# Two additions of GpSimd held back for VectorE's passes, in the second phase of a binary residual block on eight cores

## The chip, the cores and the metric

The kernel runs on 8 NeuronCores of one Trainium2 chip. Each core has a matrix engine (TensorE, PE in the profile), VectorE (DVE), ScalarE (ACT), GpSimd (POOL) and SyncE (SP), which issues most DMAs. The metric is the device time in microseconds of the slowest core.

## What is computed

The reference takes 32 images of 256 channels of 28 x 28 pixels and runs two binary convolutions, each with a batch norm over all images, a residual addition and a two-slope "maxout":

```
a1  = binary_activation(x)
out = batchnorm(conv3x3(a1, binarize_weight(w1))) + x
x1  = pos1 * relu(out) - neg1 * relu(-out)
a2  = binary_activation(x1)
out = batchnorm(conv3x3(a2, binarize_weight(w2))) + x1
out = pos2 * relu(out) - neg2 * relu(-out)
```

The forward value of `binary_activation` is a sign, and so is that of `binarize_weight` up to one scale and offset for each output channel.

## The kernel before, in words

Every core computes the first convolution of all 32 images in full, for all 256 channels (two halves of 128 partitions, "lower" o = 0 and "upper" o = 1). For the second convolution a core computes only its own 32 output channels, and packs four images into 128 partitions; such a group of four is a quad here, and there are 8.

The change lies in the second phase, a loop over m = 0 to 43 that every engine runs in its own program order. It handles image m as follows.

- TensorE, `finish_spread(m, 0)` and `finish_spread(m, 1)` (lines 518 to 529, matmuls at L466), puts the batch norm's position terms of each half into PSUM. For the upper half it first adds x itself with an fp32 identity product, `finish_input(m)` (L515), except for every fourth image (m = 1, 5, 9, 13, ...), for which GpSimd adds both halves.
- VectorE, `normalize(m, 0)` and `normalize(m, 1)` (L945), makes `late` = conv x scale + PSUM.
- GpSimd, `add_input(m)`, adds x to the lower half (L1159), and for every fourth image to the upper half as well (L1163).
- ScalarE, `signs2(m)` (L706, L708), takes two signs of each half, one with either slope.
- VectorE, `larger_sign(m)` (L951), three iterations later, takes the larger of the two and so makes image m's input to the second convolution.

Around this, with M = 6 + 4g for quad g and step 0 to 3 for iteration M to M + 3: VectorE makes the core's own channels' maxout of quad g with two passes at step 0, `own_branch(g)` (L957) and `own_maxout(g)` (L961); at step 1 it copies quad g's channel sums out of PSUM (`copy_channel_sums2`, L972, "vert"); at step 2 it copies quad g - 1's second convolution out of PSUM (L966), and at step 3 takes its statistics (L989). GpSimd turns the sums of quad g into a box sum: at step 2 (behind `add_input(M + 2)`) "hor" (L1147) and "sums" (L1148), at step 3 (behind both additions of image M + 3) "box" (L1151). TensorE adds the box sum into quad g's product with `spread2(g)` (L554) in iteration M + 5, between the two halves of image M + 5. The second convolution itself (L543) and its channel sums (L452) are cut into pieces and lie between the halves in TensorE's order.

Three waits matter here. VectorE's copy and TensorE's spread both wait for the box sum of the quad before, and TensorE's loop has the spread ahead of the upper half:

```
def copy_channel_sums2(g):
    dve.wait_ge(box_ready, QUADS + g)
def spread2(g, halves=(0, 1)):
    pe.wait_ge(box_ready, QUADS + g + 1)
if step == 1 and 0 <= g - 1 < QUADS:
    spread2(g - 1, (0, 1) if g - 1 < QUADS - 1 else (1,))
if m < IMAGES:
    finish_spread(m, 1)
```

SyncE's queue loads image m + 3 half by half into the slot of image m, each half behind the addition that freed it (`x_added`, `upper_added`), then moves image m's own channels (`own_moved`, L366), for which `own_branch` waits. All of this is one queue in program order.

Of the kernel before, what the change touches and what calls it, by code (L numbers as in the profile page):

```python
# [24 lines left out]
QUAD = 128 // OWN  # L25
QUADS = IMAGES // QUAD
# [18 lines left out]
START = 6  # L45
# [28 lines left out]
def binary_resnet_block(nc, x, w1, w2, params, ident16, rows16, const32, out):  # L74
# [5 lines left out]
    with ctx:  # L80
# [3 lines left out]
        def sem(name):  # L84
            return ctx.enter_context(nc.semaphore(name))
# [87 lines left out]
        def x1(g):  # L173
            return conv[:, QUAD * g + 1, :, :].rearrange("p o f -> p (o f)").bitcast(fp32)

        def spare(g, k):
            return conv[:, QUAD * g + 2 + k, :, :].rearrange("p o f -> p (o f)").bitcast(fp32)

        def inner(n):
            whole = q[:, n % Q_SLOTS, 0:HALVES * PLANE].rearrange("p (h a b) -> p h a b", h=HALVES, b=PAD_COLS)  # L180
            return whole[:, :, 1:SIDE + 1, COL0:COL0 + SIDE]
# [106 lines left out]
        q2_ready = sem("q2_ready")  # L288
# [6 lines left out]
        x1_ready = sem("x1_ready")  # L295
# [505 lines left out]
        def _(dve):  # L801
# [136 lines left out]
            def normalize(m, o):  # L938
                slot = m % V_SLOTS
                dve.wait_ge(fin_term, 2 * m + o + 1)  # L940
                if m >= V_SLOTS and o == 0:
                    old = m - V_SLOTS
                    dve.wait_ge(signs_done, old + 1)
                    dve.wait_ge(own_moved[old % QUAD], 16 * (old // QUAD + 1))
                stt(late[:, slot, o, :].rearrange("p (r c) -> p r c", r=2),  # L945
                    conv[:, m, o, :].rearrange("p (r c) -> p r c", r=2), scale[:, o:o + 1], prod[:, o, :, 0:TILE],
                    ALU.mult, ALU.add).then_inc(fin_used, 1)

            def larger_sign(m):
                dve.wait_ge(signs_done, m + 1)  # L950
                tt(inner(m), inner(m), other_sign[:, m % 2, :].rearrange("p (o r c) -> p o r c", o=HALVES, c=SIDE),  # L951
                   ALU.max).then_inc(q2_ready, 1)

            def own_branch(g):
                for j in range(QUAD):
                    dve.wait_ge(own_moved[j], 16 * (g + 1))
                ts(spare(g, 0), x1(g), 0.0, own_bend, ALU.max, ALU.mult).then_inc(straight_ready, 1)  # L957

            def own_maxout(g):
                dve.wait_ge(straight_ready, g + 1)  # L960
                stt(x1(g), x1(g), own_neg, spare(g, 0), ALU.mult, ALU.add).then_inc(x1_ready, 1)  # L961

            def copy_z2(g):
                dve.wait_ge(z2_done, g + 1)
                for r in range(2):
                    last = copy(z2(g)[:, TILE * r:TILE * r + TILE], z2_bank(g, r)[:, 0:TILE])  # L966
                last.then_inc(z2_copied, 1)

            def copy_channel_sums2(g):
                dve.wait_ge(chan_done, QUADS + g + 1)  # L970
                dve.wait_ge(box_ready, QUADS + g)
                copy(vert[:, 0:BAND], term[:, 0, 0:BAND]).then_inc(chan_copied, 1)  # L972
# [95 lines left out]
            rows(fboxval, ftapval, D_of[1], early=True)  # L1068
            for m in range(IMAGES + 3 * QUAD):
                g, step = (m - START) // QUAD, (m - START) % QUAD  # L1070
                if 0 <= m - 3 < IMAGES:
                    larger_sign(m - 3)
                if m < IMAGES:
                    normalize(m, 0)
                if step == 0 and 0 <= g < QUADS:
                    own_branch(g)
                if step == 1 and 0 <= g < QUADS:
                    copy_channel_sums2(g)
                    if g == QUADS - 1:
                        last_box_sums()  # L1080
                if step == 2 and 0 <= g - 1 < QUADS - 1:
                    copy_z2(g - 1)
                if m < IMAGES:
                    normalize(m, 1)
                if step == 0 and 0 <= g < QUADS:
                    own_maxout(g)
                if step == 3 and 0 <= g - 1 < QUADS:
                    statistics2(g - 1)
            norm_coefficients2()
            ts(diagonal, ident32, scale2, None, ALU.mult).then_inc(diagonal_ready, 1)  # L1090
            for k in range(QUADS + AHEAD):
                if k < len(ON_VECTOR):
                    g = ON_VECTOR[k]
# [3 lines left out]
                if k >= AHEAD:  # L1097
                    g = k - AHEAD
# [6 lines left out]
        def _(pool):  # L1105
# [49 lines left out]
            def add_input(m):  # L1155
                slot = m % V_SLOTS
                pool.wait_ge(half_loaded[0][m % X_SLOTS], 16 * (m // X_SLOTS + 1))
                pool.wait_ge(fin_used, 2 * m + 1)
                tt(late[:, slot, 0, :], late[:, slot, 0, :], xs[:, m % X_SLOTS, 0, :], ALU.add).then_inc(x_added, 1)  # L1159
                if upper_by_pool(m):  # L1160
                    pool.wait_ge(half_loaded[1][m % X_SLOTS], 16 * (m // X_SLOTS + 1))
                    pool.wait_ge(fin_used, 2 * m + 2)
                    tt(late[:, slot, 1, :], late[:, slot, 1, :], xs[:, m % X_SLOTS, 1, :], ALU.add).then_inc(upper_added, 1)  # L1163
# [13 lines left out]
            for m in range(IMAGES + 3 * QUAD):  # L1177
                g, step = (m - START) // QUAD, (m - START) % QUAD
# [80 lines left out]
```

## Time and profile before

| | us |
|---|---|
| median of 3 runs | 452.75 (452.35 to 453.96) |
| the profiled execution | 453.17 |
| its span on the slowest core (core 4) | 451.4 |
| spans of the 8 cores | 447.5 to 451.4 |
| busy on the slowest core: DVE, PE, ACT, POOL | 405.3, 380.7, 341.3, 164.7 |
| second phase, from the first L945 to the last | 269.9 to 411.1 |

Times in rows are microseconds from the start of the span, on core 4 where nothing else is said. An instruction's time in the timeline runs from its dispatch, so time in which it stood ready but was held up is inside its duration, not in the idle time ahead of it. TensorE's granted clock is given as a share of 2.4 GHz: 0.50 is 1.2 GHz.

### The profile page before, as it was taken

How to read it: one execution, taken by the hardware profiler on the slowest of the kernel's cores; microseconds unless marked ns; L12 is line 12 of the kernel's file. 1: busy time of each engine (PE TensorE's matmuls, PEld its weight loads, DVE VectorE, ACT ScalarE, POOL GpSimd, SP SyncE). 2: the span in 40 equal slices, each digit the busy share in tenths (PEclk: the TensorE clock that was granted, in tenths of full speed). 3: DMA queues.
4: the chain of work that ended last, by engine and by line, in shares of the span. 5: the costliest groups of instructions: out<-in, count | busy, mean ns of one | idle time of the engine just before them, and what ended most of it. 6: DMA issues, size and time to landing. Idle time of an engine off the chain costs nothing.

```text
span 451.4 us, 8393 instructions; the slowest of 8 cores (447.5 to 451.4 us)
## 1 busy us (share of the span) xinstructions
PE 380.7 (84%) x3281; PEld 189.4 (42%) x3281; DVE 405.3 (90%) x622; ACT 341.3 (76%) x430; POOL 164.7 (36%) x145
## 2 busy tenths in 40 slices
PE   0299799999999999999999547799879989797962
PEld 0154354555555555555545212244434434343531
DVE  4679999989899898998989976899999999999586
ACT  1988778878788788887856538887979779796055
POOL 7003015240030401204021008558768577595022
PEclk9999899999999999999999855699998999997987
DMA  7976332332423423321060007786665766740006
GB/s 203 339 226 219 110 106 86 130 111 104 144 96 120 144 81 134 134 84 70 13 203 0 0 1 203 222 233 186 204 197 166 239 176 192 209 124 19 3 36 249
DMA packets 18279, 62.22 MB, mean 138 GB/s; under 512 B 2624, under 2 KB 3008, under 8 KB 18112
## 3 DMA queue, kind: packets, MB, share of 16 engines
q1 hardware_dynamic: 17664, 61.45, 43.2%
q8 instruction: 26, 0.43, 0.4%
q10 hardware_dynamic: 576, 0.24, 0.2%
q14 instruction: 13, 0.11, 0.1%
HBM read 55.26 MB, written 3.21 MB: 130 GB/s over the span
## 4 chain that ended last, share of the span: by engine, by line
PE 51%; DVE 24%; POOL 10%; issue 8%; ACT 3%; DMA 3%; SPq 1%; DVEq 0%; POOLq 0%; ACTq 0%
PE prod L500 37%; DVE late L945 6%; DVE q L951 3%; PE term L466 3%; PE prod L515 3%; DMA xs<-x 3%; DVE conv L961 3%; POOL late L1159 2%; PE prod L543 2%; POOL late L1163 2%; POOL hor L1147 2%; DVE late L900 1%; DVE late L915 1%; PE prod L452 1%; POOL box L1151 1%
## 5 line engine op out<-in xcount | busy, mean ns | idle before, releaser
L500 PE MATMUL prod<-q,w1t 128*128 128x392 f16 (+3 forms) x1152 | 204.4, 331 | 0.7 <-ACT w1t L728 0.6
L500 PEld LDWEIGHTS prod<-q,w1t 128*128 128x128 f16 x1152 | 107.4, 98 | 84.9 <-issue 14.1
L706 ACT ACTIVATE q<-late,small 128x784 f16<-128x784 f32 x64 | 66.2, 1035 | 24.0 <-DVE q L951 22.3
L1159 POOL TENSOR_TENSOR late<-late,xs 128x784 f32<-128x784 f32 x32 | 59.8, 1868 | 57.5 <-DVE late L945 56.5
L674 ACT ACTIVATE late<-prod 128x784 int16<-128x784 f32 x64 | 52.6, 823 | 27.8 <-PE prod L500 27.8
L1140 POOL TENSOR_TENSOR vert<-sums 128x420 f16<-128x420 f16 x8 | 7.3, 908 | 177.4 <-ACT sums L686 177.4
L945 DVE SCALAR_TENSOR_TENSOR late<-conv,small,prod 128x784 f32<-128x784 int16 x64 | 64.4, 1020 | 8.0 <-PE prod L466 7.9
L908 DVE TENSOR_TENSOR conv<-conv,late 128x1568 int16<-128x1568 int16 x64 | 66.7, 1042 | 0.1
L915 DVE SCALAR_TENSOR_TENSOR late<-conv,term 128x784 f32<-128x784 int16 x60 | 58.0, 966 | 9.5 <-PE term L466 7.9
L708 ACT ACTIVATE w1t<-late,small 128x784 f16<-128x784 f32 x64 | 65.7, 1027 | 0.0
L900 DVE SCALAR_TENSOR_TENSOR late<-late,prod 128x784 int16<-128x784 int16 x64 | 61.8, 966 | 3.6 <-ACT late L674 3.5
L679 ACT ACTIVATE late<-late 128x784 f32<-128x784 f32 x64 | 54.4, 850 | 3.7 <-DVE late L915 3.7
L642 ACT ACTIVATE q<-xs,small 128x1568 f16<-128x1568 f32 x32 | 54.0, 1687 | 0.7 <-DMA xs<-x 0.7
L515 PE MATMUL prod<-xs,c 128*128 128x392 f32 x96 | 45.0, 599 | 4.5 <-DVE late L945 4.5
L543 PE MATMUL prod<-q,w2t 128*32 128x378 f16 (+3 forms) x792 | 40.9, 347 | 3.2 <-DVE conv L966 3.2
L951 DVE TENSOR_TENSOR q<-q,w1t 128x1568 f16<-128x1568 f16 x32 | 41.4, 1294 | 0.7 <-ACT w1t L708 0.7
L674 ACT ACTIVATE conv<-prod 128x784 int16<-128x784 f32 x32 | 26.4, 824 | 15.8 <-PE prod L500 15.8
L466 PE MATMUL prod<-box,place 64*128 64x392 f16 x136 | 24.2, 368 | 12.0 <-DVE late L945 10.4
L900 DVE SCALAR_TENSOR_TENSOR conv<-conv,prod 128x784 int16<-128x784 int16 x32 | 30.9, 967 | 0.1
L515 PEld LDWEIGHTS prod<-xs,c 128*128 128x128 f32 x96 | 18.9, 218 | 21.3 <-DVE late L945 9.3
L543 PEld LDWEIGHTS prod<-q,w2t 128*32 128x32 f16 x792 | 20.0, 101 | 18.2 <-issue 6.4
L466 PE MATMUL term<-box,place 64*128 64x392 f16 x120 | 20.6, 339 | 3.8 <-DVE late L915 3.8
(164 smaller groups left out, 379.0 us busy)
## 6 DMA issues: line engine op xcount, KB each, us to landing
xs<-x SPq DMA_DIRECT2D x32, 784.0 KB, 4.5
xs<-x SPq DMA_DIRECT2D x64, 392.0 KB, 4.4
conv<-late SPq DMA_DIRECT2D x32, 98.0 KB, 3.8
out<-conv SPq DMA_DIRECT2D x8, 392.0 KB, 2.5
conv<-w SPq DMA_DIRECT2D x6, 384.0 KB, 8.5
conv<-w SPq DMA_DIRECT2D x1, 1152.0 KB, 17.7
c<-const ACTq DMA_DIRECT2D x1, 128.0 KB, 10.1
masks<-rows SPq DMA_DIRECT2D x1, 98.0 KB, 17.3
```

The source lines that it names most:

```text
L466: last = nc.tensor.matmul(bank[:, r, 0:TILE], place[part, n % QUAD, o, :], box[part, n // QUAD, :], start=start, stop=True)
L500: last = nc.tensor.matmul(prod[:, i, r, 0:TILE].rearrange(rc, c=SIDE)[:, part[0], part[1]], w1c[:, GROUP_CHUNKS * i + c, :], window(n, h, ...
L515: nc.tensor.matmul(prod[:, 1, r, 0:TILE], ident32, xs[:, m % X_SLOTS, 1, TILE * r:TILE * r + TILE], start=True, stop=False)
L543: last = nc.tensor.matmul(z2_bank(g, r)[OWN * j:OWN * j + OWN, 0:TILE].rearrange(rc, c=SIDE)[:, part[0], part[1]], w2t[:, h, tap, :], wind ...
L674: nc.scalar.activation(to.rearrange("p (r c) -> p r c", r=2), prod[:, i, :, 0:TILE], ACT.Copy, scale=1.0 / PACK).then_inc(upper_ready, 1)
L706: nc.scalar.activation(inner(m)[:, o, :, :], late[:, slot, o, :].rearrange(rc, c=SIDE), ACT.Sign, bias=bias_sign[:, o:o + 1], scale=scale_ ...
L708: last = nc.scalar.activation(other_sign[:, m % 2, o * PIX:(o + 1) * PIX], late[:, slot, o, :], ACT.Sign, bias=bias_sign[:, o:o + 1], scal ...
L900: stt(to.rearrange("p (r c) -> p r c", r=2), up.rearrange("p (r c) -> p r c", r=2), -PACK, prod[:, i, :, 0:TILE], ALU.mult, ALU.add).then_ ...
L908: tt(whole, whole, hl[:, n % 2, i - 1, :, :].rearrange("p o f -> p (o f)"), ALU.add).then_inc(ready, 1)
L915: stt(z[:, o, :].rearrange("p (r c) -> p r c", r=2), conv[:, n, o, :].rearrange("p (r c) -> p r c", r=2), 1.0, bank[:, :, 0:TILE], ALU.mul ...
L945: stt(late[:, slot, o, :].rearrange("p (r c) -> p r c", r=2), conv[:, m, o, :].rearrange("p (r c) -> p r c", r=2), scale[:, o:o + 1], prod ...
L1159: tt(late[:, slot, 0, :], late[:, slot, 0, :], xs[:, m % X_SLOTS, 0, :], ALU.add).then_inc(x_added, 1)
```

## The change

In VectorE's loop the larger sign of image M - 3 moves between the two passes over the own channels, and these go ahead of both normalizations of image M. On GpSimd, the lower addition of image m (from 2 on) waits for the larger sign of image m - 2, which VectorE makes in its iteration m + 1. Where the iteration m + 1 is a step 0 (m = 5, 9, 13, ..., 29) it waits for `own_maxout` of that iteration as well. Nothing is added or removed but waits.

```
             for m in range(IMAGES + 3 * QUAD):
                 g, step = (m - START) // QUAD, (m - START) % QUAD
+                if step == 0 and 0 <= g < QUADS:
+                    own_branch(g)
                 if 0 <= m - 3 < IMAGES:
                     larger_sign(m - 3)
+                if step == 0 and 0 <= g < QUADS:
+                    own_maxout(g)
                 if m < IMAGES:
                     normalize(m, 0)
-                if step == 0 and 0 <= g < QUADS:
-                    own_branch(g)
...
                 if m < IMAGES:
                     normalize(m, 1)
-                if step == 0 and 0 <= g < QUADS:
-                    own_maxout(g)
...
                 pool.wait_ge(fin_used, 2 * m + 1)
+                if m >= 2:
+                    pool.wait_ge(q2_ready, m - 1)
+                if m + 1 >= START and (m + 1 - START) % QUAD == 0:
+                    pool.wait_ge(x1_ready, (m + 1 - START) // QUAD + 1)
                 tt(late[:, slot, 0, :], late[:, slot, 0, :], xs[:, m % X_SLOTS, 0, :], ALU.add).then_inc(x_added, 1)
```

VectorE before, from the larger sign that opens an iteration of step 0 to the end of the next iteration:

```order
L951 TENSOR_TENSOR q<-q,w1t 128x2x28x28 [waits signs_done]
L945 SCALAR_TENSOR_TENSOR late<-conv,small,prod 128x784 [waits own_moved2,signs_done,fin_term]
L957 TENSOR_SCALAR conv<-conv,small 128x784 [waits own_moved2,own_moved3,own_moved1,own_moved0]
L945 SCALAR_TENSOR_TENSOR late<-conv,small,prod 128x784 [waits fin_term]
L961 SCALAR_TENSOR_TENSOR conv<-conv,prm 128x784 [waits straight_ready]
L951 TENSOR_TENSOR q<-q,w1t 128x2x28x28 [waits signs_done]
L945 SCALAR_TENSOR_TENSOR late<-conv,small,prod 128x784 [waits own_moved3,signs_done,fin_term]
L972 CAST vert<-term 128x420 [waits box_ready,chan_done]
L945 SCALAR_TENSOR_TENSOR late<-conv,small,prod 128x784 [waits fin_term]
```

The same two iterations with the change:

```order
L957 TENSOR_SCALAR conv<-conv,small 128x784 [waits own_moved2,own_moved3,own_moved1,own_moved0]
L951 TENSOR_TENSOR q<-q,w1t 128x2x28x28 [waits signs_done]
L961 SCALAR_TENSOR_TENSOR conv<-conv,prm 128x784 [waits straight_ready]
L945 SCALAR_TENSOR_TENSOR late<-conv,small,prod 128x784 [waits own_moved2,signs_done,fin_term]
L945 SCALAR_TENSOR_TENSOR late<-conv,small,prod 128x784 [waits fin_term]
L951 TENSOR_TENSOR q<-q,w1t 128x2x28x28 [waits signs_done]
L945 SCALAR_TENSOR_TENSOR late<-conv,small,prod 128x784 [waits own_moved3,signs_done,fin_term]
L972 CAST vert<-term 128x420 [waits box_ready,chan_done]
L945 SCALAR_TENSOR_TENSOR late<-conv,small,prod 128x784 [waits fin_term]
```

The two passes (L957, L961) now stand around the sign, and both normalizations (L945) come behind them; the rest of the quad stands as it did.

GpSimd with the change, from "hor" and "sums" of a quad to its box sum and the next quad's first addition (the additions, L1159 and L1163 before, are L1164 and L1168 here):

```order
L1147 TENSOR_TENSOR hor<-vert 128x392
L1148 TENSOR_TENSOR sums<-vert,masks 128x392
L1164 TENSOR_TENSOR late<-late,xs 128x784 [waits q2_ready,fin_used,x1_ready,half_loaded00,pool_step]
L1168 TENSOR_TENSOR late<-late,xs 128x784 [waits fin_used,half_loaded10]
L1151 TENSOR_TENSOR box<-hor,sums 128x392
L1164 TENSOR_TENSOR late<-late,xs 128x784 [waits fin_used,q2_ready,half_loaded01,box_ready]
```

GpSimd's instructions stand in the order of before; `q2_ready` and `x1_ready` are new among the waits, and the box sum is behind the addition that has both. The orders of TensorE, ScalarE and SyncE are unchanged.

## Rows read from the trace of the kernel before

**Rows 1.** Windows view: 20 us of the second phase; busy time by engine.
```profile
core 4: us, PE busy (x) PEld busy (x) DVE busy (x) ACT busy (x) POOL busy (x), PEclk, DMA share, GB/s
360.00:380.00 20.00, 17.46 (x256) 8.13 (x252) 20.00 (x21) 16.80 (x18) 15.10 (x10) 1.00 0.69 196
```

**Rows 2.** Timeline, VectorE around an iteration of step 0: start, duration, what.
```profile
362.59 1.02 DVE L989 BATCH_NORM_STATS2 zst<-conv 128x6 f32<-128x392 f32 x2
363.54 1.55 DVE L951 TENSOR_TENSOR q<-q,w1t 128x1568 f16<-128x1568 f16 x1
...
365.95 1.29 DVE L957 TENSOR_SCALAR conv<-conv,small 128x784 f32<-128x784 f32 x1
367.16 1.02 DVE L945 SCALAR_TENSOR_TENSOR late<-conv,small,prod 128x784 f32<-128x784 int16 x1
368.10 2.68 DVE L961 SCALAR_TENSOR_TENSOR conv<-conv,prm 128x784 f32<-128x784 f32 x1
370.70 0.96 DVE L951 TENSOR_TENSOR q<-q,w1t 128x1568 f16<-128x1568 f16 x1
```

**Rows 3.** Timeline, GpSimd in the same stretch.
```profile
362.39 1.86 POOL L1159 TENSOR_TENSOR late<-late,xs 128x784 f32<-128x784 f32 x1
364.22 2.60 POOL L1163 TENSOR_TENSOR late<-late,xs 128x784 f32<-128x784 f32 x1
366.78 1.25 POOL L1151 TENSOR_TENSOR box<-hor,sums 128x392 f16<-128x392 f16 x1
368.11 1.84 POOL L1159 TENSOR_TENSOR late<-late,xs 128x784 f32<-128x784 f32 x1
```

**Rows 4.** View by source line, whole run: duration in ns, least, median, most.
```profile
L957 DVE TENSOR_SCALAR conv<-conv,small x8: 624/1288/1294, 293.0 to 417.3; 128x784 f32<-128x784 f32 x8
L961 DVE SCALAR_TENSOR_TENSOR conv<-conv,prm x8: 1033/2680/2694, 295.3 to 417.9; 128x784 f32<-128x784 f32 x8
L1151 POOL TENSOR_TENSOR box<-hor,sums x15: 922/1536/1549, 44.8 to 414.0; 128x392 f16<-128x392 f16 x15
L1147 POOL TENSOR_TENSOR hor<-vert x15: 837/839/1587, 43.0 to 411.6; 128x392 f16<-128x392 f16 x15
L1148 POOL TENSOR_TENSOR sums<-vert,masks x15: 860/866/876, 43.8 to 413.1; 128x392 f16<-128x392 f16 x15
```

**Rows 5.** Timeline, TensorE around a spread of the box sum (L554), with idle time before.
```profile
357.14 0.34 PE L466 MATMUL prod<-box,place 64*128 64x392 f16 x2
...
360.25 0.34 PE L466 MATMUL prod<-box,place 64*128 64x392 f16 x2
...
368.08 0.34 PE L554 MATMUL prod<-box,place 64*128 64x392 f16 x2 [0.75 <-POOL box L1151]
...
369.87 0.34 PE L466 MATMUL prod<-box,place 64*128 64x392 f16 x2
...
372.67 0.34 PE L466 MATMUL prod<-box,place 64*128 64x392 f16 x2 [1.39 <-DVE late L945]
...
374.15 1.55 PE L515 MATMUL prod<-xs,c 128*128 128x392 f32 x4 [0.39 <-DVE late L945]
375.64 0.34 PE L466 MATMUL prod<-box,place 64*128 64x392 f16 x2
```

**Rows 6.** Timeline, VectorE: image 6's larger sign, own maxouts of quads 1 and 6.
```profile
303.29 2.01 DVE L951 TENSOR_TENSOR q<-q,w1t 128x1568 f16<-128x1568 f16 x1
...
312.62 2.68 DVE L961 SCALAR_TENSOR_TENSOR conv<-conv,prm 128x784 f32<-128x784 f32 x1
...
405.10 2.68 DVE L961 SCALAR_TENSOR_TENSOR conv<-conv,prm 128x784 f32<-128x784 f32 x1
```

**Rows 7.** TensorE, end of the phase: timeline of core 4, then core 5, clock of core 4.
```profile
407.14 3.12 PE L543 MATMUL prod<-q,w2t 128*32 128x392 f16 x72
413.44 5.93 PE L543 MATMUL prod<-q,w2t 128*32 128x392 f16 x72 [3.18 <-DVE conv L966]
419.15 2.42 PE L452 MATMUL term<-q,sel 128*32 128x420 f16 x48
...
411.47 4.36 PE L543 MATMUL prod<-q,w2t 128*32 128x392 f16 x72 [3.19 <-DVE conv L966]
...
414.00:418.00 4.00, 4.00 (x56) 1.92 (x52) 3.31 (x6) 2.36 (x3) 1.55 (x1) 0.50 0.00 0
```

**Rows 8.** View by source line: the loads of x (L332), issue to landing.
```profile
DMA to landing us min/median/max: 3.0/4.4/8.9
```

## The prediction

> **What bounds the kernel now.** I read the windows first, then the second phase's timeline engine by engine, then the durations by source line, and last TensorE at the phase's end. The change touches the second phase alone. There VectorE has no idle time: 20.00 of 20 us [rows 1]. But part of that is no work. The addition of image M - 1 on GpSimd runs until 364.25; VectorE's sign, dispatched at 363.54, ends at 365.09, 0.84 after it, and GpSimd's next addition, dispatched at 364.22, takes 2.60 [rows 2, 3]. So the two take turns, whole instructions at a time. The same is seen in own_branch, 1.29 where 0.62 is the least, and own_maxout, 2.68 where 1.03 is the least [rows 2, 4]: it starts at 368.10 with an addition and ends 0.83 after that addition's end at 369.95. The normalization in between (1.02 at 367.16, during the box sum) isn't held up: it reads one operand from PSUM. On these three passes VectorE loses 0.59 + 0.67 + 1.65 = 2.9 us in each quad, where 0.96 is a free sign. The period of a quad is (405.10 - 312.62) / 5 = **18.50 us** [rows 6]. TensorE works 17.46 of 20 us [rows 1], so 16.15 of these 18.50, and it waits only 0.75 for the box sum [rows 5].
>
> **The change part by part.** *What it takes away* is most of those 2.9 us: the additions now start behind the sign and run beside normalizations.
>
> *What it adds* is a chain. The addition of image M - 1 started in iteration M - 1; now it waits for own_maxout in iteration M. Queued behind it on GpSimd are the upper addition of that image, the box sum, and the addition of image M. For the box sum wait VectorE's copy of the channel sums and TensorE's box spread, and in TensorE's order the upper half of image M + 1 stands behind that spread. I walk one quad with t = 0 at the end of own_maxout; instructions back to back follow each other 0.08 sooner than their durations (362.59 + 1.02 against 363.54 [rows 2]).
>
> - Lower addition: starts about 0.15 after its releaser (an estimate between the 0.05 from box sum to spread in [rows 3, 5] and 0.3), takes 1.86 [rows 3]: ends at 2.0.
> - VectorE makes two normalizations, 2 x 0.94, and stands ready with the sign of M - 2 at 1.9, ahead of the upper addition. The sign holds the ports 0.84, to 2.85. The upper addition ends 1.73 after a sign it stood behind (365.09 to 366.82 [rows 2, 3]): 4.6. If the addition comes first, the same four pieces end 0.1 later.
> - Box sum, 0.92 alone [rows 4]: **5.45**. Before, it ended at 368.03 [rows 3], before own_maxout had got the ports.
> - TensorE: box spread, input product, spread. From the box's end at 368.03 to the spread at 369.87 is 1.84, and its 0.34 [rows 3, 5] makes the upper normalization of M + 1 start at 7.65. VectorE has then waited, first for the box and then for TensorE, some 3.4 us since 3.8, when it had finished that image's lower half.
> - From there TensorE sets the pace. Upper spread of M + 1 to that of M + 2: 375.64 - 369.87 less the waits of 1.39 and 0.39, so 4.0; to that of M + 3: 360.25 - 357.14 = 3.1 [rows 5]. The upper normalization of M + 3 starts at 14.75; with it (0.94) and the statistics (0.95) VectorE reaches own_branch at 16.65.
> - The addition of M + 2 waits for the sign of M. That ends at 11.65 + 0.94 + 0.96 = 13.55, so addition, hor (0.84) and sums (0.86) [rows 4] end at 17.2. Own_branch stands behind the sums and needs 0.36 more, then sign 0.88 and maxout 0.95: **19.4**.
>
> So a quad goes from 18.5 to 19.4 with TensorE at full clock: 5 x 0.9 = **+4.5 us** between the maxouts of quads 1 and 6.
>
> *Head.* The first maxout has no box sum behind it, so the phase's start gains. Image 6's sign, at 303.29 with 2.01 before [rows 6], starts at about 304.0: image 8's upper half is now loaded behind the upper addition of image 5, at 296.6, lands 4.4 later [rows 8], and product, spread and normalization follow. From there VectorE has sign, two normalizations, branch, sign and maxout, 5.0, and waits 1.8 (0.3 for a spread, 1.5 for hor and sums): 310.8, against 312.62 + 2.68 = 315.3: **-4.5**.
>
> *Tail.* Before, the last channel sums end at 421.57, 13.8 after the maxout of quad 6 [rows 6, 7]. Now TensorE has its first 72 matmuls (3.12 [rows 7]) behind the box at 7.55 + 3.1 = 10.7, the next 72 to 13.8 at full clock, and the sums' second half waits for the sign of image 31, which now stands behind own_branch and thus behind a DMA of image 31's channels: addition from 9.6 to 11.5, landing 2 to 4 later, branch and sign 1.4, half of 2.4 for the sums: 16.1 to 18.1, say 17.3: **+3.5**. Together +3.5 us, if the clock holds.
>
> *The clock.* TensorE reaches the box spread at 14.4 + 7.1 = 21.5, so 2.1 into the next quad (7.1 is from 360.25 to 368.08 less 0.75 [rows 5]), and waits there until 5.5: **3.4 us without a matmul in each quad**, where it was 0.75. The nearest row is the tail: TensorE waits 3.18, and 72 matmuls that took 3.12 at 2.4 GHz take 5.93, with the granted clock at 0.50, 1.2 GHz [rows 7]. There are eight such rows, one a core, from 4.36 (core 5 [rows 7]) to 5.93, mean 4.95: 1.2 to 2.8 us lost, 1.83 on average. Behind the wait of 1.39 the next input product still takes 1.55 [rows 5]. As 9 us of TensorE's work lie on the path behind the box, I take the loss whole: in five quads 5 x 1.83 = **+9.2**, and in the sixth, where the tail waits for a DMA anyway, 0.3. The ends are nothing and 5 x 2.8 = 14.
>
> The Trainium skill (TensorE: Matmul & The Clock Gate, section "HAM oscillation") describes a kernel whose matrix engine falls back to the low clock at each round's wait. Here the trace shows one such fall a core, behind the one long wait that the phase has.
>
> The sum is 4.5 - 4.5 + 3.5 + 9.2 + 0.3 = +13.0. The profiled execution took 453.17 for a span of 451.4, so 466.2 would come of it; the median shown is 0.4 lower: **465.5 us**.
>
> **The rivals.**
>
> *The ports were all of it (faster).* If the box sum ended before TensorE asks for it, 2.1 after own_maxout, no one would wait for it, and the 2.9 us saved would be real down to TensorE's own 16.15 a quad: 5 x 2.35 = 11.8, the head's 4.5, and about 1 back in the tail: 437.5 us. For it speaks that VectorE is full and loses 2.9 to the ports [rows 1, 2]. Against it, that additions and box alone last 1.86 + 1.73 + 0.9 behind the gate. It decides whether the box sum ends by 2.1 or at 5.45. The Trainium skill (SBUF: State Buffer, "Summary: rules for kernel authors") has the later of two such instructions block fully, and advises to schedule whichever is off the critical path. By the first half of that rule this rival holds, and rows 2 and 3 agree with it (2.68 against 1.03); its second half speaks against this change, as GpSimd's chain is on the path here.
>
> *The chain without the clock.* The wait comes, but the clock stays up, or falls mostly within the wait: +3.5, 456.3 us. For it, TensorE is fully busy on both sides of the wait; against it, eight cores of eight.
>
> *One wait for another.* The upper addition, hor, sums and box aren't gated, so part of the blocking stays, and what goes is returned as a wait for the box: the quad stays at 18.5, 452 to 453 us. The period would have to come out 0.9 shorter than walked.
>
> *The loads come late too.* Image M + 2's upper half is loaded behind the upper addition, from 4.6; TensorE wants it at 9.7. It lands after 4.4, at most 8.9 [rows 8]. With landings of 6, one us more a quad: 471 us.
>
> **How the numbers follow.** The forecast with its clock gets 0.58, the late loads on top 0.05, the chain without the clock 0.15, one wait for another 0.09, the ports 0.13. A measurement of this kernel tells about 0.5% from no change, 2.3 us. Slower by more: 0.58 + 0.05 + 0.15 = 0.78; within: 0.09; faster by more: 0.13. The forecast's own range goes from a loss of 1.2 (462.5) to 2.8 (470.5) in a quad. The range of 8 in 10 leaves out the ports and what lies beyond the late loads: from 455, just under the chain without the clock, to 473.
>
> **What would show it.** In the changed kernel's timeline own_maxout should take about 1.0 instead of 2.7, and the sign before it under 1.0. VectorE should idle ahead of L972 and of the next normalization, released by the box sum and by TensorE; TensorE should idle 3 us or more ahead of L554 in six quads, released by the box sum; and the input product behind it should take well over its 1.55 [rows 5] with the granted clock at 0.50. The maxouts should follow each other by 21 us, 19.4 at full clock. The prediction is wrong if L554 waits under 2 us, if the clock stays at 1.00 behind those waits, or if VectorE stays without idle time.

## The result: 469.81 us against 453.02, and the profile after

The changed kernel takes 469.81 us (median of 4 runs, 468.88 to 470.68), the kernel before in the same series 453.02 (4 runs, 452.35 to 453.96): a ratio of **1.0377 [1.0356, 1.0398]**, 16.8 us slower. The profiled execution took 469.42 us with a span of 467.6 on core 0, the slowest (464.4 to 467.6 over the eight); it stands 16.2 above the span of before. Rows of the changed kernel are from core 0.

Windows of the second phase, the second of them the 20 us that answer to [rows 1], the last three around one box sum; columns as in [rows 1].
```profile
300.00:410.00 110.00, 90.82 (x1113) 40.68 (x1114) 79.96 (x94) 81.99 (x86) 63.80 (x41) 0.89 0.62 179
360.00:380.00 20.00, 18.68 (x222) 8.12 (x222) 15.26 (x19) 13.85 (x16) 10.27 (x8) 0.84 0.57 162
335.00:339.00 4.00, 0.68 (x14) 0.13 (x6) 2.53 (x3) 2.65 (x3) 4.00 (x3) 1.00 0.35 100
339.00:343.00 4.00, 3.78 (x16) 1.53 (x20) 0.69 (x2) 4.00 (x6) 2.01 (x2) 0.58 0.91 240
343.00:347.00 4.00, 4.00 (x56) 1.83 (x52) 3.92 (x6) 3.12 (x5) 1.85 (x1) 1.00 0.68 212
```

VectorE, which had no idle time in its 20 us, now idles 30 of 110 us. In the 20 us TensorE shows more busy time than before (18.68 against 17.46) but fewer matmuls (222 against 256), at a mean granted clock of 0.84: at the low clock each takes longer. The last three rows show one turn: TensorE almost idle for 4 us while GpSimd is busy throughout, then 4 us busy at 0.58, then 1.00 again.

Timeline, VectorE of the changed kernel around the own channels' passes of one quad.
```profile
331.81 0.96 DVE L951 TENSOR_TENSOR q<-q,w1t 128x1568 f16<-128x1568 f16 x1
332.69 1.02 DVE L961 SCALAR_TENSOR_TENSOR conv<-conv,prm 128x784 f32<-128x784 f32 x1
333.64 1.96 DVE L945 SCALAR_TENSOR_TENSOR late<-conv,small,prod 128x784 f32<-128x784 int16 x2
335.52 1.06 DVE L951 TENSOR_TENSOR q<-q,w1t 128x1568 f16<-128x1568 f16 x1
...
339.27 0.60 DVE L972 CAST vert<-term 128x420 f16<-128x420 f32 x1 [1.74 <-POOL box L1151]
342.90 1.03 DVE L945 SCALAR_TENSOR_TENSOR late<-conv,small,prod 128x784 f32<-128x784 int16 x1 [3.04 <-PE prod L466]
```

The maxout is no longer blocked: it (L961) takes 1.02 where it took 2.68 [rows 2], and so it is in all eight quads, as the view by source line has it (least, median, most in ns, to be read beside [rows 4]):
```profile
L961 DVE SCALAR_TENSOR_TENSOR conv<-conv,prm x8: 1021/1024/1029, 292.0 to 436.5; 128x784 f32<-128x784 f32 x8
```
What VectorE saved, and more, it stands idle for: 1.74 ahead of the copy and 3.04 ahead of the next upper normalization. The maxouts of quads 1 to 6 start at 311.73, 332.69, 353.60, 375.82, 396.80 and 417.78: a period of (417.78 - 311.73) / 5 = 21.21, where it was 18.50.

Timeline, GpSimd of the changed kernel, and below it TensorE, in the same quad.
```profile
333.89 1.86 POOL L1164 TENSOR_TENSOR late<-late,xs 128x784 f32<-128x784 f32 x1 [2.43 <-DVE conv L961]
335.70 2.58 POOL L1168 TENSOR_TENSOR late<-late,xs 128x784 f32<-128x784 f32 x1
338.25 0.92 POOL L1151 TENSOR_TENSOR box<-hor,sums 128x392 f16<-128x392 f16 x1
```
```profile
335.34 0.34 PE L466 MATMUL prod<-box,place 64*128 64x392 f16 x2
339.22 0.50 PE L554 MATMUL term<-box,place 64*128 64x392 f16 x1 [3.55 <-POOL box L1151]
...
339.66 2.92 PE L515 MATMUL prod<-xs,c 128*128 128x392 f32 x4
342.52 0.34 PE L466 MATMUL prod<-box,place 64*128 64x392 f16 x2
```

GpSimd waits 2.43 us for the maxout and then runs three instructions in a row; TensorE, ready at 335.67, has to wait for the third. The input product behind that wait takes 2.92 where it takes 1.55 at full clock [rows 5].

The list of TensorE's waits, whole run: total, times, longest.
```profile
PE prod L554 <- POOL box L1151: 14.0, 4, 3.6
PE term L554 <- POOL box L1151: 7.1, 2, 3.5
```

Six waits with 21.1 us together, about 3.5 each, where one took 0.75 [rows 5].

### The profile page after: what moved, and what is told of

Same layout as the page of the kernel before. It is cut to its first block, busy times and chain, and to the rows that moved or that the text cites. A ratio compares the mean times of both kernels' runs of the same rounds, so it can differ in the third digit from the quotient of the medians.

```text
span 467.6 us, 8406 instructions; the slowest of 8 cores (464.4 to 467.6 us)
## 1 busy us (share of the span) xinstructions
PE 385.8 (83%) x3281; PEld 191.4 (41%) x3281; DVE 386.9 (83%) x622; ACT 342.8 (73%) x430; POOL 157.9 (34%) x145
## 4 chain that ended last, share of the span: by engine, by line
PE 50%; DVE 17%; DMA 9%; issue 9%; POOL 8%; ACT 5%; SPq 1%; DVEq 0%; POOLq 0%
PE prod L500 36%; DMA conv<-late 5%; PE prod L515 4%; POOL late L1164 4%; PE term L466 3%; DMA conv<-w 3%; POOL late L1168 2%; DVE q L951 2%; PE term L543 2%; PE prod L543 2%; DVE conv L961 2%; DVE conv L957 1%; DVE late L915 1%; DVE late L900 1%; PE prod L452 1%
## 5 line engine op out<-in xcount | busy, mean ns | idle before, releaser
L945 DVE SCALAR_TENSOR_TENSOR late<-conv,small,prod 128x784 f32<-128x784 int16 x64 | 64.7, 1026 | 29.4 <-PE prod L466 29.0
L1164 POOL TENSOR_TENSOR late<-late,xs 128x784 f32<-128x784 f32 x32 | 59.5, 1859 | 83.3 <-DVE q L951 46.6
L515 PE MATMUL prod<-xs,c 128*128 128x392 f32 x96 | 49.6, 651 | 6.5 <-DVE late L945 4.8
L543 PE MATMUL prod<-q,w2t 128*32 128x378 f16 (+3 forms) x792 | 38.8, 334 | 0.0
L951 DVE TENSOR_TENSOR q<-q,w1t 128x1568 f16<-128x1568 f16 x32 | 34.1, 1065 | 1.4 <-ACT w1t L708 1.4
L515 PEld LDWEIGHTS prod<-xs,c 128*128 128x128 f32 x96 | 20.4, 235 | 23.7 <-issue 11.2
```

The lines of the kernel that those rows point to most:

```text
L515: nc.tensor.matmul(prod[:, 1, r, 0:TILE], ident32, xs[:, m % X_SLOTS, 1, TILE * r:TILE * r + TILE], start=True, stop=False)
L543: last = nc.tensor.matmul(z2_bank(g, r)[OWN * j:OWN * j + OWN, 0:TILE].rearrange(rc, c=SIDE)[:, part[0], part[1]], w2t[:, h, tap, :], wind ...
```

## The experiments

Twelve kernels, each against the kernel before on the same chip. The theory: with the additions gated, the chain addition, upper addition, box sum ends late, TensorE waits for it, and its clock falls behind that wait. The rivals are that the new order of VectorE alone costs the time (through the ports, the access to SBUF for which a pass of VectorE and one of GpSimd took turns in [rows 2, 3]), that the waits cost it without the clock, or that something behind the box sum would bound the quad anyway.

| kernel | us (median) | ratio to before | period of a quad |
|---|---|---|---|
| the change | 469.81 | 1.0377 [1.0356, 1.0398] | 21.21 |
| order without the two waits | 457.24 | 1.0121 [1.0085, 1.0158] | 19.44 |
| larger-sign wait without the order | 455.39 | 1.0052 [1.0034, 1.0069] | 19.25 |
| no wait for the maxout | 465.50 | 1.0294 [1.0269, 1.0319] | 20.65 |
| waits at every fourth image only | 463.01 | 1.0226 [1.0210, 1.0242] | 20.57 |
| wait at the other three only | 463.57 | 1.0234 [1.0211, 1.0257] | 20.44 |
| filler ahead of the spread | 459.37 | 1.0158 [1.0136, 1.0180] | 19.55 |
| upper additions on TensorE | 451.65 | 0.9983 [0.9969, 0.9996] | 18.73 |
| box sum early | 466.25 | 1.0308 [1.0283, 1.0332] | 20.91 |
| ... and four slots | 455.79 | 1.0066 [1.0043, 1.0090] | 18.93 |
| ... and own passes a step later | 451.86 | 0.9984 [0.9969, 0.9999] | 18.37 |
| ... and the maxout two steps later | 452.39 | 0.9981 [0.9963, 1.0000] | 18.31 |
| before, box early and four slots | 452.37 | 0.9994 [0.9976, 1.0012] | 18.81 |

The period is the distance of the maxouts of quads 1 and 6, over five, on the core that the profile shows.

**The parts of the change by themselves.** First the order of VectorE alone: both waits of GpSimd taken out of the changed kernel.

```diff
-                if m >= 2:
-                    pool.wait_ge(q2_ready, m - 1)
-                if m + 1 >= START and (m + 1 - START) % QUAD == 0:
-                    pool.wait_ge(x1_ready, (m + 1 - START) // QUAD + 1)
```

> The change without its two waits on GpSimd: only VectorE's order is new. Theory: no chain, so TensorE's wait ahead of L554 is 1 us or less, and the passes are blocked by the ports about as before; 450 to 456. Rival (the new order itself is what costs): 460 or more.

It took 457.24, 5.0 us above before (452.26) and one us over the upper end of what was expected. Two rows of its timeline, GpSimd's upper addition and VectorE's sign:
```profile
368.01 2.15 POOL L1163 TENSOR_TENSOR late<-late,xs 128x784 f32<-128x784 f32 x1
```
```profile
368.39 2.60 DVE L951 TENSOR_TENSOR q<-q,w1t 128x1568 f16<-128x1568 f16 x1
370.92 1.70 DVE L961 SCALAR_TENSOR_TENSOR conv<-conv,prm 128x784 f32<-128x784 f32 x1
```

The sign between the two passes now meets the upper addition, is held up by 1.64, and the maxout behind it by 0.7: the blocking has moved from the maxout to the sign, and both normalizations stand behind it. So the order is no gain without the waits.

Then the waits without the order: the larger-sign wait put into the kernel before.

```diff
                 pool.wait_ge(fin_used, 2 * m + 1)
+                if m >= 2:
+                    pool.wait_ge(q2_ready, m - 1)
```

> The kernel before with the wait for the larger sign on GpSimd alone, VectorE's order as it was. Theory (the gate makes the box sum late, whatever VectorE's order): the box sum ends about 6 us after the larger sign that opens an iteration of step 0, TensorE waits 2 us or more ahead of L554 with the low clock behind it, 459 to 468. Rival (it takes the new order to make the loss): 455 or less.

455.39, 2.8 us above before (452.59 there), under the expected range and just above its rival's 455. The wait for the box sum is there, 2.0 to 2.5 us in each quad, but what follows it differs. Two quads of TensorE's timeline in this kernel:
```profile
352.98 0.34 PE L554 MATMUL prod<-box,place 64*128 64x392 f16 x1 [2.46 <-POOL box L1151]
...
353.25 1.91 PE L515 MATMUL prod<-xs,c 128*128 128x392 f32 x4
...
355.52 2.06 PE L543 MATMUL prod<-q,w2t 128*32 128x392 f16 x24
...
372.82 0.34 PE L554 MATMUL prod<-box,place 64*128 64x392 f16 x2 [2.46 <-POOL box L1151]
373.09 1.58 PE L515 MATMUL prod<-xs,c 128*128 128x392 f32 x4
...
374.88 1.13 PE L543 MATMUL term<-q,w2t 128*32 128x392 f16 x24
```

Two waits of 2.46 us: behind one the matmuls run at half speed (24 of them in 2.06), behind the other at full speed (1.13). The maxouts follow each other by 18.3 us in two of the five quads and by 19.8 to 19.9 in three. So the waits without the order cost nothing in a quad while the clock holds (18.3 against 18.50), and 1.5 more where it falls. The order and this wait cost 5.0 and 2.8 alone. Together, without the maxout's wait, they cost 13.2 (the next kernel, 465.50 against 452.26), and with it 16.8: the sum of parts is no forecast here.

Which of the waits makes the chain? Three kernels take them apart. The maxout's wait taken out of the changed kernel (`x1_ready`):

```diff
-                if m + 1 >= START and (m + 1 - START) % QUAD == 0:
-                    pool.wait_ge(x1_ready, (m + 1 - START) // QUAD + 1)
```

> The change without the wait for the own maxout (x1_ready); the wait for the larger sign stays. Theory: VectorE has the maxout dispatched right behind the sign, before the addition can start, so the addition stands behind it all the same and nothing changes: 468 to 471.5. If that wait holds the additions by itself, about 0.9 us a quad come back: 464 to 466.

465.50, 4.3 us less than the change. That is under the expected range and inside the 464 to 466 of the other case, though the mechanism of the first was seen:
```profile
352.68 1.02 DVE L961 SCALAR_TENSOR_TENSOR conv<-conv,prm 128x784 f32<-128x784 f32 x1
```
```profile
352.92 2.50 POOL L1162 TENSOR_TENSOR late<-late,xs 128x784 f32<-128x784 f32 x1 [1.48 <-DVE q L951]
```

The addition is dispatched during the maxout, waits for it at the ports (2.50 instead of 1.86), and ends 1.72 after it, where with the wait it ended 2.04 after it (333.71 to 335.75 above). TensorE still waits 3.2 for the box sum. In four of its five quads the change takes 20.9 to 21.0, here all take 20.55 to 20.70: that is the 0.3 of the hand-over. The remaining quad of the change takes 22.2 for another reason (the clock, below). So the other case's time came out, but not by its 0.9 a quad: the five quads give back 5 x (21.21 - 20.65) = 2.8, about half of it by the hand-over.

Both waits kept, but only at the images whose upper half GpSimd adds; and the larger-sign wait kept at the three others only:

```diff
-                if m >= 2:
+                if m >= 2 and upper_by_pool(m):
```

> The change with its waits on GpSimd kept for every fourth image alone, the one whose additions stand ahead of the box sum; the other additions start as before. Theory (this one gate makes the chain): TensorE waits 3 us or more ahead of L554, the clock falls behind it, and the time stays at 463 to 471. Rival (the loss is spread over all gates): 460 or less, with a wait under 2 us.

```diff
-                if m >= 2:
+                if m >= 2 and not upper_by_pool(m):
...
-                if m + 1 >= START and (m + 1 - START) % QUAD == 0:
-                    pool.wait_ge(x1_ready, (m + 1 - START) // QUAD + 1)
```

> The change with its wait for the larger sign kept for the other three images and none for every fourth one. Theory: the box sum ends about 2.4 after the own maxout, when TensorE comes to ask for it, so it waits under 1.5 us and the clock stays up; VectorE's passes are blocked by the ungated additions again; 455 to 461. Rival (the loss is spread over all gates): 464 or more.

The first took 463.01, at the lower end of what was expected, with six waits of 3.1 to 4.2 for the box sum: the waits at every fourth image, one in four, make the chain. The second took 463.57 and not the expected 455 to 461, just under its rival's 464. There TensorE does not wait for the box sum at all, but the addition runs into the own passes again (sign 2.61, maxout 2.63), and TensorE waits for VectorE instead:
```profile
356.54 0.34 PE L466 MATMUL prod<-box,place 64*128 64x392 f16 x2 [1.63 <-DVE late L945]
...
357.52 2.67 PE L515 MATMUL prod<-xs,c 128*128 128x392 f32 x4 [0.48 <-DVE late L945]
```

The input product takes 2.67: the clock fell behind 1.63 + 0.48 us of waits. My expectation had no clock term there. So the wait at every fourth image is enough for the chain, but it is not true that the other three cost nothing: with the new order, which costs 5.0 by itself, they bring as much by another way. How much of that is the clock's no run separates.

**The clock by itself.** Matmuls into columns of PSUM that nothing reads (added work of 2.48 us, no result of it used) fill the wait ahead of the spread, 44 of them a quad.

```diff
+                if step == 1 and 1 <= g < QUADS - 1:
+                    pe.wait_ge(fin_used, 2 * m)
+                    for _ in range(FILL):
+                        nc.tensor.matmul(prod[:, 1, 0, TILE:512], ident, c16[:, 0:512 - TILE], start=True, stop=True,
+                                         skip_group_check=True)
                 if step == 1 and 0 <= g - 1 < QUADS:
                     spread2(g - 1, (0, 1) if g - 1 < QUADS - 1 else (1,))
```

> The change with 44 matmuls more on TensorE (identity by constants into unused PSUM columns) in each of six quads, ahead of the box spread, where it waits 3.5 us; they add work that nobody uses. Theory (of the loss, 1.8 us a quad is the low clock behind that wait): the input product behind L554 takes 1.6 instead of 2.9, the maxouts come 19.2 to 19.8 apart instead of 21.2, and the time is 459 to 463. Rival (the chain alone makes the loss, the low clock lies beside other waits): 468 or more.

459.37, as expected. TensorE of this kernel (its lines stand one further, those of VectorE and GpSimd six further):
```profile
353.37 2.48 PE L603 MATMUL prod<-c 128*128 128x120 f16 x44
356.95 0.34 PE L555 MATMUL prod<-box,place 64*128 64x392 f16 x1 [1.09 <-POOL box L1157]
...
357.22 1.58 PE L516 MATMUL prod<-xs,c 128*128 128x392 f32 x4
```

The spread still waits for the box sum, at the same place in the quad; the product behind it takes 1.58, and the granted clock from 300 to 410 is 1.00 (it was 0.89). The change without its clock falls is 459.4 - 452.3 = 7.1 us slower than before, and the falls cost the rest, **about 10 us**: 16.8 - 7.1 = 9.7 with each kernel against before in its own series, 469.8 - 459.4 = 10.4 between the two medians. Work was added, and the kernel got faster.

**Is it GpSimd's chain?** The upper additions of every fourth image given to TensorE's input product, as for the other images:

```diff
-            return (m - START) % QUAD == QUAD - 1
+            return False
```

> The change with the upper additions of every fourth image taken from GpSimd and given to TensorE, as for all other images (one fp32 identity product more in a quad). Theory: the box sum ends 1.8 sooner and the loads no longer wait for an upper addition, so TensorE waits under 1.5 us ahead of L554 and not for xs<-x; TensorE has about 17.7 us of work a quad and bounds it; 447 to 454. Rival (the gates cost by themselves): 460 or more.

451.65, within what was expected, 0.9983 [0.9969, 0.9996] of before: all that the change lost is back. TensorE's timeline there:
```profile
353.34 0.34 PE L554 MATMUL prod<-box,place 64*128 64x392 f16 x1 [1.36 <-POOL box L1151]
...
353.61 1.58 PE L515 MATMUL prod<-xs,c 128*128 128x392 f32 x4
```

With one addition less in the chain the wait is 1.36, the clock holds, and the quad takes 18.73, though TensorE has one input product more in it. The same edit lets the upper half of x be loaded without waiting for an addition, so it does not tell the box sum from that load; the next kernel does.

**What stands behind the box sum.** Here the chain was taken apart the other way: the box sum moved ahead of both additions, right behind "hor" and "sums".

```diff
                 if step and 0 <= g < QUADS - 1:
-                    box_sums(QUADS + g, step - 1)
+                    for part in {1: (0,), 2: (1, 2), 3: ()}[step]:
+                        box_sums(QUADS + g, part)
```

> The change with one thing moved on GpSimd: the box sum of a quad directly behind hor and sums, ahead of the two additions of the next image. Theory (the loss is the box sum queued behind the gated additions): TensorE waits under 1 us ahead of L554, the granted clock stays at 1.00 there, the own maxouts follow each other by 16.5 to 17.5 us instead of 21.2, and the time falls below that of before, to 444 to 449. Rival (the gates cost by themselves, through late signs and late loads): the maxouts stay 19 us or more apart and the time is 460 or more.

This missed: 466.25, not 444 to 449; the maxouts are 20.91 apart, as the rival had it (19 or more). The wait for the box sum is gone from the list, but TensorE waits further on in the quad, for x of image M + 2:
```profile
344.78 1.55 PE L515 MATMUL prod<-xs,c 128*128 128x392 f32 x4 [2.65 <-DMA xs<-x]
...
364.52 2.95 PE L515 MATMUL prod<-xs,c 128*128 128x392 f32 x4 [3.40 <-DMA xs<-x]
```

Six such waits, 18.8 us together. The load goes into the slot that the gated upper addition frees (its end, 340.48, and the load's issue, 340.50), and lands 4.2 later. In the changed kernel the same load was hidden behind the wait for the box sum. So one more slot for x:

```diff
-Q_SLOTS, X_SLOTS, V_SLOTS = 10, 3, 4
+Q_SLOTS, X_SLOTS, V_SLOTS = 10, 4, 4
```

> The kernel with the box sum moved ahead of the two additions, and four slots for x instead of three, so that the load of an image's half no longer waits for the addition three images earlier but four. Theory (with the box sum early, the wait that took its place is the load behind the upper addition): TensorE's waits for xs<-x vanish, the clock stays up, the maxouts come 16.5 to 18 apart, and the time is 444 to 450, below that of before. Rival (another wait stands behind this one, or the gates cost by themselves): 458 or more.

455.79, and not 444 to 450, but under the rival's 458. The waits for x are gone, 10.5 us with them; a third wait takes their place. VectorE, and TensorE behind it:
```profile
367.32 0.63 DVE L957 TENSOR_SCALAR conv<-conv,small 128x784 f32<-128x784 f32 x1 [3.27 <-DMA conv<-late]
```
```profile
368.88 2.29 PE L452 MATMUL term<-q,sel 128*32 128x420 f16 x24 [3.33 <-DVE q L951]
```

`own_branch` is now the first pass of an iteration, with the sign queued behind it, and waits for the own channels' DMA, which starts only behind a gated addition: seven waits, 15.4 us. The passes themselves are free of the ports here (sign 0.99 on average, maxout 1.03). So the own passes one step later, with the maxout's wait moved along:

```diff
-                if step == 0 and 0 <= g < QUADS:
+                if step == 1 and 0 <= g < QUADS:
                     own_branch(g)
...
-                if step == 0 and 0 <= g < QUADS:
+                if step == 1 and 0 <= g < QUADS:
                     own_maxout(g)
...
-                if m + 1 >= START and (m + 1 - START) % QUAD == 0:
-                    pool.wait_ge(x1_ready, (m + 1 - START) // QUAD + 1)
+                if m >= START and (m - START) % QUAD == 0:
+                    pool.wait_ge(x1_ready, (m - START) // QUAD + 1)
```

> The kernel with the early box sum and four slots for x, and both passes over the own channels one iteration later, around the next larger sign; the first addition of the next quad is the one that waits for them. Theory (the third wait is own_branch's, for the DMA of the last image's own channels, 1.5 to 3.3 us a quad, with the sign queued behind it): VectorE no longer waits ahead of L957 and TensorE no longer ahead of L452; the maxouts come 16.5 to 17.5 apart instead of 18.9 and the time is 441 to 447, below that of before. Rival (the gates cost by themselves): 452 or more.

451.86, not 441 to 447. The DMA waits are gone, and the ports are back. VectorE, and TensorE in the same stretch:
```profile
348.31 1.70 DVE L957 TENSOR_SCALAR conv<-conv,small 128x784 f32<-128x784 f32 x1
349.94 2.63 DVE L951 TENSOR_TENSOR q<-q,w1t 128x1568 f16<-128x1568 f16 x1
```
```profile
354.51 0.34 PE L466 MATMUL prod<-box,place 64*128 64x392 f16 x2 [2.09 <-DVE late L945]
...
356.00 2.58 PE L515 MATMUL prod<-xs,c 128*128 128x392 f32 x4 [0.39 <-DVE late L945]
```

From 311 to 405 five maxouts take 5.1 us where before they took 13.4, but six passes of `own_branch` take 10.0 (before 7.7) and twenty signs 25.9 (before 24.7): of 8.3 us saved 3.5 are lost again at the two passes ahead of it, and in this quad TensorE's clock falls besides. The maxout another step later, with its wait:

```diff
-                if step == 1 and 0 <= g < QUADS:
+                if step == 2 and 0 <= g < QUADS:
                     own_maxout(g)
...
-                if m >= START and (m - START) % QUAD == 0:
+                if m > START and (m - START) % QUAD == 1:
```

> As the kernel with the own passes one iteration later, but with the two passes in two iterations: own_branch ahead of one larger sign, own_maxout behind the next one. Theory (what was left there is TensorE's wait of 2.1 us in each quad for a normalization that stands behind both passes and the sign): that wait falls below 1.3, the maxouts come 17.2 to 17.8 apart instead of 18.3, and the time is 445 to 449. Rival (TensorE's and VectorE's turns on the two PSUM banks bound a quad at 18.3 however the passes lie): 451 to 453.

452.39, again not the expected 445 to 449 but what the rival had, 451 to 453 with a quad of 18.3. In every other quad VectorE's sign now waits 3.2 us for ScalarE, in a quad in which GpSimd's addition was held up at the ports (3.19). Why the quad stays at 18.3 in both kernels stays open: what these runs show is that VectorE and TensorE wait for each other in it, and no run tests the reason that the rival gives. As a control, the early box sum and the fourth slot in the kernel before:

> The kernel before, without the gates, with the early box sum and the four slots for x. Theory: neither is a wait on the path there, since VectorE is busy all the time, a third of a quad's blocked time included, so nothing changes: 450 to 454, maxouts 18.3 to 18.7 apart. Rival (it is these two, and not kept-apart ports, that make a faster kernel): 447 or less.

452.37, as expected: these two edits give nothing by themselves. (The period of 18.81 in the table holds one quad of 20.16; the other four take 18.46 to 18.48.) No version is clearly faster than the kernel before: the lowest ratios, 0.9981 to 0.9984, have intervals that end at 0.9996 to 1.0000.

## Why the prediction was right where it was, and where not

The forecast, 465.5 with a range of 455 to 473 and 0.78 for slower, named what happened in the quads: a chain on GpSimd behind the maxout, TensorE's wait for the box sum, and the low clock behind it. (Its own steps, 466.2 less 0.4, give 465.8 and not 465.5.) Its walk of a quad can be laid beside the rows of the quad above (t = 0 at 333.71, the end of its maxout):

| step | predicted | measured |
|---|---|---|
| lower addition ends | 2.0 | 2.04 |
| larger sign ends | 2.85 | 2.87 |
| upper addition ends | 4.6 | 4.57 |
| box sum ends | 5.45 | 5.46 |
| TensorE's wait ahead of L554 | 3.4 | 3.55 |
| upper normalization of M + 1 starts, at full clock | 7.65 | 9.19 - 1.54 = 7.65 |
| maxout ends, at full clock | 19.4 | 20.91 - 1.54 = 19.37 |

(1.54 is 2.92 - 1.55 for the input product and 0.50 - 0.33 for the spread.) That the two additions, the sign and the box sum take the ports in turn was read from [rows 2, 3], and holds to a few hundredths. The sums, with the maxouts and the last channel sums of both kernels:

| term | predicted | measured |
|---|---|---|
| head, to the end of quad 1's maxout | -4.5 | 312.75 - 315.30 = -2.55 |
| five quads, with the clock | 4.5 + 9.2 = 13.7 | 106.05 - 92.48 = 13.57 |
| tail, with the clock | 3.5 + 0.3 = 3.8 | 19.04 - 13.79 = 5.25 |
| together | 13.0 | 16.27 |

**The clock** was sized right in the five quads as a mean: 21.21 - 19.4 = 1.81 a quad, where 1.83 was taken from the eight rows of the tail [rows 7]. That the mean fits so well is in part luck: four quads lose 1.5 to 1.6, one (353.60 to 375.82) 2.8, because there the 24 matmuls behind the product ran low too, 2.06 instead of 1.13. The filler shows it as a cause and not only as a companion: with the wait left and the clock held, the quad takes 19.55, and 19.4 had been walked for full clock. The Trainium skill (TensorE: Matmul & The Clock Gate, "HAM oscillation") describes this pattern, a matrix engine that falls to the low clock at each round's wait; the trace agrees in all six quads, with products of 2.28 to 2.98 us behind waits of 3.4 to 3.6.

One reading ahead of the forecast was incomplete. It found one fall a core before, in the tail, and a full-clock product behind the wait of 1.39. But in one quad on each of the eight cores of the kernel before, the product behind that wait and the next one of 0.39 takes 2.39 to 2.77. On core 4:
```profile
335.67 0.34 PE L466 MATMUL prod<-box,place 64*128 64x392 f16 x2 [1.39 <-DVE late L945]
...
337.16 2.66 PE L515 MATMUL prod<-xs,c 128*128 128x392 f32 x4 [0.39 <-DVE late L945]
```

There the fall cost next to nothing: VectorE waits 0.54 for TensorE behind it, at 343.2, its one wait from 300 to 410, and the quad still takes 18.49, like the others (18.48 to 18.51). In the change VectorE waits for TensorE behind the box sum in every quad, and there the falls lengthen the quad.

**The head failed as a step.** It was walked through VectorE, the additions and the spreads, and left out the own channels' DMA of the first quads, which stands behind a gated addition. The chain of waits of the changed kernel, head, and the rows of the tail in it:
```profile
300.82 1.85 POOL late L1164
...
302.69 0.33 SPq L332
...
303.07 5.97 DMA conv<-late
...
309.17 1.07 DVE conv L957
...
430.15 1.89 POOL late L1164
432.04 0.02 SPq L365
...
432.10 2.07 DMA conv<-late
```

`own_branch` of quad 1 starts when that DMA lands, at 309.1, 5.97 after its start, where the one in the tail takes 2.07. On the way VectorE itself was late too: image 6's sign started at 305.99, not 304.0, behind an input product at the low clock (2.95). The two come out at the same instant, so neither alone would give it back. In the filler's kernel, where that product ran at full clock, VectorE was ready for the branch at 308.1 and waited 1.86 for the DMA; its maxout ended at 312.4, still 1.6 later than the walk's 310.8. The same DMA is the one that bounded the kernel with four slots: it had been in the prediction only in the tail.

**The tail's clock failed as a term.** I had put 0.3 on the sixth quad's fall, because a DMA is waited for there anyway. But that DMA stands behind an addition that waits for a sign that stands behind the upper normalization, which the low clock made late. VectorE at the end of the phase, and TensorE's last channel sums, to be read beside [rows 7]:
```profile
428.06 1.03 DVE L945 SCALAR_TENSOR_TENSOR late<-conv,small,prod 128x784 f32<-128x784 int16 x1 [3.11 <-PE prod L466]
...
434.29 0.63 DVE L957 TENSOR_SCALAR conv<-conv,small 128x784 f32<-128x784 f32 x1 [0.48 <-DMA conv<-late]
434.83 1.70 DVE L951 TENSOR_TENSOR q<-q,w1t 128x1568 f16<-128x1568 f16 x1
```
```profile
436.59 1.25 PE L452 MATMUL term<-q,sel 128*32 128x420 f16 x24 [1.41 <-DVE q L951]
```

The normalization at 428.06 comes 9.3 after the maxout's end at 418.80, not 7.65; the addition, the DMA, the branch and the sign follow one another from there to the sums. So the fall moved the DMA as well. In the filler's kernel the last sums end 427.64 - 410.17 = 17.5 after the maxout, and 17.3 had been walked; with the fall it is 19.0, so 1.6 and not 0.3.

Of the rivals, *the ports were all of it* is out: the box sum ended at 5.46, and its 2.1 was the condition. The Trainium skill (SBUF: State Buffer, "Summary: rules for kernel authors") advises to schedule whichever of the two engines is off the critical path; the runs agree that this is the point of the case: VectorE's maxout took 1.02 as meant, and the chain that was held back for it was the one TensorE waited for. *The chain without the clock* is what the filler's kernel measures, 7.1 us against the 3.5 that I gave it; its profiled execution shows 6.1 of it between the last sums (427.64 against 421.57), of which the head accounts for 1.6, the quads for 0.8 and the tail for 0.2 of what was missing. *One wait for another* is out too: the quad did not stay at 18.5 but takes 21.21, and 19.55 with the clock held. *The loads come late too* did not show in the quads of the change, but was there one step behind: with the wait for the box sum gone, the same loads cost 18.8 us of waits.

Along the chain of four kernels that began with the early box sum my expectations were too good each time. In the first two the error was the same: a wait was taken away, and the next one, on another queue behind the same gated addition, was not walked. In the last two the ports came back, and I had not walked which pass would meet which addition.

## What to carry to other kernels

An instruction that is held back so that another engine runs undisturbed takes along all that is queued behind it: its engine's next results, the slot that it frees, and each DMA that waits for it; walk each of these to its reader before the gain is counted, and walk again after each cure. A wait that is added to an engine with a granted clock can cost twice, once itself and once behind itself, and work that nobody needs can be cheaper than the idle time. Measure the parts of such a change apart and together: here 5.0 and 2.8 us alone made 13.2 together, and 16.8 with the third part.

## What the runs showed of the hardware that I had not expected

- The same wait of 2.46 us ahead of L554 was followed by matmuls at the low clock in one quad and at the full clock in another (24 matmuls in 2.06 and 1.13), in the same execution; and waits of 1.63 and 0.48 with the spreads between them were followed by a product of 2.67, waits of 1.39 and 0.39 by one of 1.55 in some quads and of 2.66 in another. So in these rows the length of the wait alone does not tell whether the clock falls. In the change a fall costs up to 1.4 us in the four matmuls of the product, and 2.8 in all where it lasts longer.
- An addition already dispatched took the ports sooner after a VectorE pass than one released by a semaphore: it ended 1.72 after the pass, against 2.04.
